# Six small moves of work between the stages of a two-layer sequence model

## The diff under test

- The seven empty matmuls of `keep_warm` in front of and behind the first matmul are gone.
- Between the two stores of the last block, the first pair's next 16 tokens and the second pair's first 112 tokens are loaded. What is left for behind the last store is 16 tokens of each. The second pair was loaded as a whole behind the last store.
- The feed-forward weights of layer 0 were loaded behind pair 12's records. They are now loaded in four parts, one behind each of the pairs 12 to 15. Those of layer 1 are loaded in the same order as four parts.
- The determinants' factors (`de`, `phi`) are computed by GpSimd (`enter`), behind its group 11, not by VectorE.
- `scale` works on a whole group in one call of 128x1024, where it was two of 128x512.
- In attention, a pair's query projection is issued behind the long scores, ahead of the values, where it was behind the turn of the long slot.

```diff
-        keep_warm(WARM[0])
         pe.wait_ge(s["row_loaded"], 16)
         pe.matmul(SPREAD[:], ones_le[0:1, :], dw_row).then_inc(s["dw_spread"], 1)
-        keep_warm(WARM[1])
...
             for q, n in LAST_PIECES if i == NBLK - 1 else ((0, STEPS),):
+                if q > 0:
+                    sp.wait_ge(stored[(NBLK - 2) % RINGX], 16 * len(range((NBLK - 2) % RINGX, NBLK - 1, RINGX)))
+                    load_tokens(sp, rec_ring(m), scratch["psi"], 0, SOONER, STEPS, loaded[slot_of(0)])
+                    load_tokens(sp, rec_ring(m), scratch["psi"], 1, 0, SOONER + STEPS, loaded[slot_of(1)])
                 sp.wait_ge(s["rec"], CHAIN * (STEPS * i + q + n))
...
-        dve.wait_ge(s["de_loaded"], 16)
-        dve.wait_ge(s["abT_taken"], 3)
-        dve.tensor_scalar(de[:, 1], de[:, 0], feL[:, 0:1], None, ALU.mult).then_inc(s["de"], 1)
-        dve.wait_ge(s["de"], 1)
         dve.wait_ge(rec, CHAIN * P)
         dve.wait_ge(s["low"], P // SPAN)
-        for row in range(2):
-            dve.tensor_tensor(phi[:, row].rearrange("p (c n) -> p c n", n=N), entry(P - 1)[:, row],
-                              de[:, row].unsqueeze(1).broadcast_to([P, 2, N]), ALU.mult).then_inc(s["phi"], 1)
...
+        def enter():
+            pool.wait_ge(s["de_loaded"], 16)
+            pool.wait_ge(s["abT_taken"], 3)
+            pool.tensor_scalar(de[:, 1], de[:, 0], feL[:, 0:1], 1.0, ALU.mult, ALU.mult).then_inc(s["de"], 1)
+            pool.wait_ge(s["de"], 1)
+            pool.wait_ge(s["rec"], CHAIN * P)
+            pool.wait_ge(s["low"], P // SPAN)
+            for row in range(2):
+                pool.tensor_tensor(phi[:, row].rearrange("p (c n) -> p c n", n=N), entry(P - 1)[:, row],
+                                   de[:, row].unsqueeze(1).broadcast_to([P, 2, N]), ALU.mult).then_inc(s["phi"], 1)
         for g in range(WEIGHED):
+            if g == SUMMED + 2:
+                enter()
...
-            if n == 0:
-                load_tokens(sp, rec, scratch["psi"], n, SOONER, P - SOONER, loaded[slot_of(n)])
+            if n <= 1:
+                load_tokens(sp, rec, scratch["psi"], n, SOONER + STEPS, STEPS, loaded[slot_of(n)])
             else:
                 load_tokens(sp, rec, scratch["psi"], n, 0, P, loaded[slot_of(n)])
-            if n == PAIRS - 4:
+            if n >= PAIRS - 4:
                 sp.wait_ge(s["prod"], 2 * HG)
-                load_ffn(sp, ffn_weights(m, 0), ins, 0, k.ffn_loaded[0])
+                load_ffn(sp, ffn_weights(m, 0), ins, 0, k.ffn_loaded[0], n - (PAIRS - 4))
...
-        def scale(q):
-            g, u = divmod(q, 2)
+        def scale(g):
             dve.wait_ge(fs["rn"], 2 * (g // 4) + 2)
             dve.wait_ge(fs["weighed"], g + 1)
-            if q >= 2:
-                dve.wait_ge(s["prod"], q - 1)
-            own = rn[:, g // 4 % 2, g % 4, u * 4 * G4:(u + 1) * 4 * G4]
-            dve.tensor_tensor(SCALED[u][:].rearrange("p (a n) -> p a n", n=N), m["bc"][:, q].rearrange("p (a n) -> p a n", n=N),
-                              own.unsqueeze(2).broadcast_to([P, 4 * G4, N]), ALU.mult).then_inc(s["scaled"], 1)
+            if g >= 1:
+                dve.wait_ge(s["prod"], 2 * g)
+            own = rn[:, g // 4 % 2, g % 4]
+            dve.tensor_tensor(k.banks[:, 2:4].rearrange("p u (a n) -> p (u a) n", n=N),
+                              m["bc"][:, 2 * g:2 * g + 2].rearrange("p u (a n) -> p (u a) n", n=N),
+                              own.unsqueeze(2).broadcast_to([P, 8 * G4, N]), ALU.mult).then_inc(s["scaled"], 1)
...
-            dve.wait_ge(s["scaled"], q + 1)
+            dve.wait_ge(s["scaled"], n + 1)
...
             if q % 2 == 1 and q + 1 < UNITS:
-                scale(q + 1)
-                scale(q + 2)
+                scale(q // 2 + 1)
...
             scores(g, LONG)
+            if 2 <= g < PAIRS - 1:
+                project_q(g + 1)
             if g >= 2:
                 values(g - 2)
...
             if g > 0:
                 turn(g - 1, LONG)
-            if 2 <= g < PAIRS - 1:
-                project_q(g + 1)
```

More of the change, by code:

```diff
@@ L44 @@
 LATE_SUMS = (3, 7, 10)
-WARM = (5, 2)
 TINY = 1e-37
@@ L445, in convolve @@
                 mm.then_inc(s["raw"], 1)
-        def keep_warm(calls):
-            for _ in range(calls):
-                pe.matmul(GATE[1][:, 0:P], k.ident[:], k.ident[:])
         def project_gate(c):
@@ L772, in _ @@
         sp.wait_ge(s["x"], TILES)
-        load_ffn(sp, ffn_weights(m, 1), ins, 1, k.ffn_loaded[1])
+        for part in range(4):
+            load_ffn(sp, ffn_weights(m, 1), ins, 1, k.ffn_loaded[1], part)
     @block.tensor
@@ L1008, in products @@
             if q % 2 == 0:
-                dve.wait_ge(loaded[slot_of(n)], 16 * (n // RL + 1 + (n % RL == 0)))
-            dve.wait_ge(s["scaled"], q + 1)
+                dve.wait_ge(loaded[slot_of(n)], 16 * (n // RL + 1 + (2, 1, 0, 0)[n % RL]))
+            dve.wait_ge(s["scaled"], n + 1)
             if q == 0:
@@ L1057, in divide @@
             if t >= 2:
-                dve.wait_ge(s["scaled"], HG * (t - 1))
+                dve.wait_ge(s["scaled"], HG // 2 * (t - 1))
             divisors(dve, m, rn[:, t % 2], t, fs["rn"], 2 * t)
@@ L1064, in _ @@
         scale(0)
-        scale(1)
         sums(SUMMED + 1)
@@ L1175, in scale_w3, with load_ffn @@
     pool.tensor_tensor(w["w3"], w["w3"], w["s3"].unsqueeze(1).broadcast_to([P, KH, D]), ALU.mult).then_inc(k.w3_scaled[layer], 1)
-def load_ffn(sp, w, ins, layer, loaded):
+def load_ffn(sp, w, ins, layer, loaded, part):
     f = {n: ins[f"f{layer}_{n}"] for n in ("w1", "w2", "h1", "h2", "w3", "s12", "s3")}
[L1180 to L1186, removed]
+    if part == 0:
+        for j, n in enumerate(("w1", "w2")):
+            sp.dma_start(w["w12"][:, j], f[n]).then_inc(loaded, 16)
+        sp.dma_start(w["s12"], f["s12"]).then_inc(loaded, 16)
+    elif part < 3:
+        sp.dma_start(w["h12"][:, part - 1], f[("h1", "h2")[part - 1]].rearrange("(c p) o -> p c o", p=P)).then_inc(loaded, 16)
+    else:
+        sp.dma_start(w["w3"], f["w3"].rearrange("(c p) o -> p c o", p=P)).then_inc(loaded, 16)
+        sp.dma_start(w["s3"], f["s3"].rearrange("(a d) -> a d", a=1).broadcast_to([P, D])).then_inc(loaded, 16)
 def attention_weights(m):
```

## What the kernel has to compute

```python
x = x + scan_mixer(layernorm(x))     # 32 heads, 32 states
x = x + ffn0(layernorm(x))           # 128 -> 512 -> 512 -> 512 -> 128
x = x + attention(layernorm(x))      # 16 heads of 64, causal
x = x + ffn1(layernorm(x))

# scan_mixer, per token t, head h, state n:
proj  = x @ W_in.T
value = silu(conv(value_raw))
bc    = value @ W_bc.T               # Bz, Bx, Cz, Cx, each divided by its norm
S = 1 / (1 + dt * k + dt * dt * A)
z = S * (z - dt * A * s + dt * Bz * u)
s = s + dt * z + dt * Bx * u
y = Cz . z + Cx . s
```

## Where the time went without the edit

| what | value |
|---|---|
| median of 3 runs | 302.69 us (301.24 to 303.55) |
| the profiled execution | 302.04 us |
| its span, slowest core (core 0) | 300.3 us; the others 294.2 to 299.5 us |
| granted TensorE clock, mean | 0.988 on core 0, 0.993 to 0.999 on the others |
| busy: PE, VectorE (DVE), ScalarE (ACT), GpSimd (POOL) | 273.6, 204.3, 176.7, 151.4 us |
| stages of core 0: scan, mixing, attention and the rest | 17.4 to 77.8, 81 to 165, from 165 us |

### One profiled run, no edit

One profiled execution on the slowest core, in us unless ns is written; L12 is line 12 of the kernel. 1 busy time (PEld: TensorE's weight loads), 2 busy tenths in 40 slices (PEclk: granted clock), 3 DMA queues, 4 the chain that ended last, 5 costly groups with the idle time before them and its releaser, 6 DMA issues.

```text
span 300.3 us, 5642 instructions; the slowest of 8 cores (294.2 to 300.3 us)
## 1 busy us (share of the span) xinstructions
PE 273.6 (91%) x1859; PEld 176.7 (59%) x1859; DVE 204.3 (68%) x677; ACT 176.7 (59%) x355; POOL 151.4 (50%) x220
## 2 busy tenths in 40 slices
PE   6899999999959798898968999999998999989994
PEld 4544334444415565666646788888445554668884
DVE  4299999999979699999693433005588778865200
ACT  2467877788853975666636545236566665644521
POOL 1376698899757798889688300000024443350000
PEclk9999999999996999999999999999999999999999
DMA  3992243336559764778990029100000000000000
GB/s 80 287 299 112 97 195 124 133 141 196 211 146 295 214 184 134 211 215 292 283 304 9 2 67 325 25 2 1 0 0 2 0 0 2 0 4 0 2 0 17
DMA packets 27125, 34.65 MB, mean 115 GB/s; under 512 B 2518, under 2 KB 22486, under 8 KB 25559
## 3 DMA queue, kind: packets, MB, share of 16 engines
q1 hardware_dynamic: 26824, 34.16, 35.8%
q10 hardware_dynamic: 272, 0.13, 0.1%
HBM read 25.68 MB, written 8.60 MB: 114 GB/s over the span
## 4 chain that ended last, share of the span: by engine, by line
PE 43%; DVE 26%; POOL 15%; issue 7%; ACT 5%; DMA 3%; DVEq 0%; POOLq 0%; SPq 0%; ACTq 0%
PE banks L1339 14%; DVE banks L419 8%; DVE banks L416 6%; POOL det L1132 5%; DVE ring L422 5%; PE banks L1553 4%; PE banks L1537 3%; POOL wide L1133 2%; POOL early L1133 2%; PE banks L1298 2%; PE banks L1527 2%; POOL early L1108 2%; POOL wide L1108 2%; PE banks L1500 2%; PE banks L266 2%
## 5 line engine op out<-in xcount | busy, mean ns | idle before, releaser
L266 PE MATMUL banks<-wide,valueT 128*128 128x512 f32 x128 | 59.4, 610 | 0.0
L1867 POOL TENSOR_SCALAR pr<-pr,rs,sg 128x512 f32<-128x512 f32 (+1 forms) x32 | 20.9, 663 | 72.3 <-DVE rs L1759 72.3
L1018 DVE TENSOR_TENSOR det<-banks,ring 128x1024 f32<-128x1024 f32 x32 | 38.3, 1219 | 9.3 <-DMA ring<-psi 5.1
L266 PEld LDWEIGHTS banks<-wide,valueT 128*128 128x128 f32 x128 | 24.4, 196 | 31.4 <-issue 30.9
L907 ACT COPY early<-banks 128x512 f32<-128x512 f32 x32 | 19.0, 594 | 29.2 <-PE banks L788 28.9
L419 DVE SCALAR_TENSOR_TENSOR banks<-ring,beta,banks 128x64 f32<-128x64 f32 x128 | 35.6, 278 | 0.0
L693 POOL TENSOR_TENSOR spare<-spare 128x512 f32<-128x512 f32 (+3 forms) x40 | 27.5, 687 | 8.0 <-ACT spare L290 5.6
L416 DVE TENSOR_TENSOR banks<-banks,bc 128x64 f32<-128x64 f32 x128 | 29.1, 227 | 1.6 <-DVE ring L422 0.8
L1339 PE MATMUL banks<-bc 128*128 128x256 f32 x128 | 28.6, 380 | 0.0
L1132 POOL TENSOR_TENSOR det<-det 128x256 f32<-128x256 f32 x32 | 23.4, 732 | 9.3 <-DVE det L1018 9.3
L422 DVE TENSOR_TENSOR ring<-ring,banks 128x64 f32<-128x64 f32 x128 | 27.4, 214 | 0.0
(11 more groups left out here) (244 smaller groups left out, 561.9 us busy)
## 6 DMA issues: line engine op xcount, KB each, us to landing
ring<-psi SPq DMA_DIRECT2D x15, 768.0 KB, 7.8
psi<-ring SPq DMA_DIRECT2D x7, 1024.0 KB, 4.0
wide<-in_w_bc SPq DMA_DIRECT2D x4, 1024.0 KB, 10.1
bc<-in_f_h SPq DMA_DIRECT2D x2, 1024.0 KB, 9.9
wide<-in_f_h SPq DMA_DIRECT2D x2, 1024.0 KB, 8.6
psi<-ring SPq DMA_DIRECT2D x2, 512.0 KB, 3.6
bc<-in_wkv SPq DMA_DIRECT2D x1, 1024.0 KB, 10.9
bc<-in_f_w SPq DMA_DIRECT2D x3, 256.0 KB, 6.1
```

Source lines behind the costliest of these rows:

```text
L266: mm = pe.matmul(k.bank[6 - g % 2 * 2 + u][:], m["valueT"][:, c, t * P:(t + 1) * P], w_bc[:, c, o:o + 4 * HN], start=(c == 0), stop=(c == 1))
L1018: dve.tensor_tensor(pp[:, q % 2].rearrange("p (i b k c n) -> p i b k c n", b=2, k=2, c=2, n=N), sc.unsqueeze(4).broadcast_to([P, G4, 2, 2, ...
L1867: pool.tensor_scalar(row, row, rs[:, g % 2, sl, h:h + 1], sg[:, sl, hd:hd + 1], ALU.mult, ALU.mult).then_inc(s["scaled"], 1)
```

## Expected

Stages with different limits: TensorE at the start and in attention, VectorE in the scan, VectorE and GpSimd in mixing. 302.7 - 1.2 - 0.4 - 2.4 + 1.2 - 1.3 = 298.6, called 299.0 us for leaks; range 296.4 to 302.2.

## Measured

Slower: a run takes 0.82% more time than it did.

The changed kernel takes 304.09 us (median of 18 runs; the kernel before 302.27 us beside it). The ratio is 1.0082, with a 95% interval of 1.0062 to 1.0102: slower by 0.8%, where a gain of 1.2% was forecast. The profiled execution's span is 302.4 us on core 1, the slowest; the others take 297.9 to 301.6 us.

What follows compares the result with a forecast made beforehand.

Steps and rivals of the forecast that it cites:

- the hand-over: Wait from scan to mixing: half-size load lands somewhat earlier, though 784 KB of loads precede the last store; 0.4 us gained.
- the sentence on the other side: Strongest no-gain case: scaling costs 0.2 us on all 15 pairs, last store 1.5 us later, start gives nothing; 303.5 us.
- The start: First microseconds: without empty calls, transposes could end near 6.95 us, not 8.88; 1.2 of 1.9 us counted as gained.
- The weights: Mixing stage: feed-forward weights loaded in parts no longer stand ahead of a pair's records (2.68 us wait); 2.4 us gained.
- The merged scaling: Mixing stage: two overlaps lost, one call's overhead regained; about 0.15 us a pair, partly hidden; 1.2 us lost.
- Attention: Attention: a query projection fills TensorE's 0.30 us idle ahead of the values, in five rounds; 1.3 us gained.
- The factors: Before mixing: moving them to GpSimd frees 2.1 us on VectorE, which the wait for first records swallows; no gain counted.
- the four terms: The sum without the hand-over: start 1.2, weights 2.4 and attention 1.3 us gained, merged scaling 1.2 us lost.

## Afterwards

### Why the prediction was wrong

Forecast were 299.0 us, with a range of 296.4 to 302.2, and a gain of over 1% as the likeliest; measured were 304.09 us against 302.27.

**The main cause** is the second pair's records, loaded between the last two stores. The first products of the mixing stage wait for the last store of records and for the load behind it, and 768 KB (96 + 672) now stand in front of that store in the same queue. It landed 6.5 to 8.0 us after its issue over the cores, where it had taken 2.9 to 4.3 us, and the first products came 14.7 us behind the end of the scan on the slowest core, where it was 10.0. With both early loads put back behind the store and all else changed, the kernel took 299.11 us (ratio to the kernel before 0.9883, where the changed kernel has 1.0082: about 6.0 us); with the loads alone added to the kernel before, it was 1.75% slower; with only the first pair's 96 KB in front of the store, it took 298.93 us. With 384 KB in front, the store took 4.8 to 6.3 us: the delay follows the bytes. The second pair's load had cost 0.25 us of waiting on the slowest core where it stood, and at most 0.62 us on any.

**The step that failed** is "I count 0.4 us" for the hand-over: a loss of 4.7 us on the slowest core was priced as a gain of 0.4 us. The prediction saw the loads ahead of the last store (it put them at 784 KB; they are 768), and granted 1.5 us to them only in the sentence on the other side. It also took the smaller load behind the store to land earlier, and on the slowest core it did not: 4.36 us for 96 KB, 4.33 us for 192 KB. The trace of before gave a warning: a load of 768 KB issued behind the last store, with only 192 KB in front of it, took 5.1 to 7.9 us to land over the cores, so a store behind such a load was at risk of losing more than the few tenths that were counted. Two more costs came with it that had no term. On two cores, the slowest among them, the last store was issued 0.6 and 1.1 us behind its data, because the loads first wait for the store before. And TensorE, idle for 4.6 to 8.5 us until the first products, came back at a granted clock of 0.50 on all cores, where four had escaped it: four passes took 3.62 us on core 1, which had taken 1.88 there. The slowest core of the kernel before had paid that already, so this second cost was new only on the four cores that had escaped it.

The Trainium skill says in "DMA: Bandwidth & Descriptors", section "Queues, rings and completion order", that each DMA engine takes the descriptors of one issuing engine's ring in order. The traces agree: with the same loads issued straight behind the last store, the store landed in 3.7 to 5.0 us, and the small load behind them, of 96 KB, took 4.3 to 7.7 us.

**The start** was right: 1.2 us were counted for leaving the empty calls out, and the scan starts 1.2 us earlier on the slowest core, 1.0 to 2.0 us over the cores. That it did not pay the full 1.9 us everywhere shows in the trace: the transposes now wait for VectorE's rows, which are complete at 7.00 us on the slowest core, and end at 7.53 us. No run left the empty calls out and nothing else.

**The weights** were right in kind: 2.4 us were counted for loading the feed-forward weights in parts, and the wait of 2.68 us for a late pair's records is gone, on all cores. No run did this part alone. In the changed kernel with scaling put back to two calls, so with the weights still in parts, the round of two pairs in which that wait had stood takes 8.8 us on every core, where it took 10.8 us on the slowest core before and 9.3 to 11.3 us over the cores. So it is worth about 2 us on the slowest core; by the medians of the cores the whole mixing stage gained only 0.4 us (69.05 against 69.4), partly because VectorE's second round got longer on the four cores that had kept full clock before (9.7 to 10.3 us, where it was 8.8).

**The merged scaling** was right in its sign, and its size lies somewhere between what was counted and twice that: 1.2 us were counted as lost, and with scaling as two calls again the kernel was 2.5 us faster by the ratios (0.9998 against 1.0082), 1.65 us of it in the mixing stage by the medians of the cores. The price of a pair, 0.15 us from the overlaps alone, was too small. The trace shows a VectorE call that needs the one just in front start not at its end but 0.09 to 0.13 us behind it, so a pair loses 0.09 + 0.09 us of overlap and 0.13 + 0.09 us of gaps, and wins back about 0.05 us: 0.35 us, as in the 3.81 us from one pair's products to the next, against 3.46 us with two calls. That the term came near all the same is owed to its other half, that the loss would be partly hidden: in every second pair VectorE waits for GpSimd anyway, and a steady round of two pairs got longer by only 0.12 us (8.88 against 8.76).

**Attention** was half of what was counted: 0.6 us on every core instead of 1.3. A round went from 6.42 to 6.25 us. The idle 0.30 us ahead of the values is gone, but the query projection (L1509 before, L1515 after) takes 0.63 us of the chain in its new place where it took 0.43. The chain of the kernel before, core 0, one round from values (L1553) to values:

```profile
236.11 1.52 PE banks L1553 x16
...
242.53 1.52 PE banks L1553 x16
244.05 1.02 PE banks L1537 x8
245.07 0.43 PE banks L1509 x2
```

The chain of the kernel after, core 1, has only TensorE in it now:

```profile
241.69 0.86 PE banks L1506 x2
242.55 0.63 PE banks L1533 x4
243.18 0.59 PE banks L1543 x4
243.77 1.06 PE banks L1533 x4
244.83 0.63 PE banks L1515 x2
245.46 1.45 PE banks L1559 x16
246.91 1.02 PE banks L1543 x8
247.94 0.86 PE banks L1506 x2
```

Why the projection takes 0.2 us more there was not tried.

**The factors**, moved from VectorE to GpSimd, were given no term, as VectorE's wait for the first records would swallow the 2.1 us. That wait was read on the slowest core, where it was 2.20 us. On cores 1, 3, 4 and 7 of the kernel before it was 0.12 us at most, so there a gain was possible. The move was not run by itself, and what it is worth stays open.

**The rest of the sum** came out near its forecast, in part by luck. Without the hand-over the four terms add up to a gain of 3.7 us, and the changed kernel with both early loads put back gained 1.17%, about 3.5 us (2.2 to 4.9 by its interval). But attention gave half of its term, and the hand-over, which should then have stayed as it was, took 8.9 us instead of 10.0 on the slowest core, as the last load landed in 2.96 us there and not in 4.33.

### What to carry to other kernels

A load that is moved early must be priced by what it stands in front of in its queue, and in bytes. Here a load whose wait had cost 0.25 us on the slowest core cost about 6 us ahead of a store that the next stage waits for, and behind that store it delayed the next small transfer instead. Before two calls are merged, look whether the merged call needs the call in front of it or is needed by the one behind it: here independent calls of VectorE overlapped by 0.09 us, and dependent ones left a gap of 0.09 to 0.13 us.

### What the runs showed of the hardware that was not expected

- The landing time of a 512 KB store by the load bytes issued right in front of it, over the eight cores: 3.4 to 3.9 us (96 KB), 4.8 to 6.3 us (384 KB), 6.5 to 8.0 us (768 KB); with none 2.9 to 4.4 us.
- A load of half the size did not land in half the time: behind the last store 192 KB took 3.1 to 4.3 us in the kernel before, and 96 KB took 2.9 to 4.6 us in the kernel after.
- VectorE, 128x1024 in float32: an independent next call started about 0.09 us ahead of the recorded end of the one in front, a dependent one 0.09 to 0.13 us behind it.
- TensorE came back at a granted clock of 0.50 from a wait of 8.47 us, and at 1.00 from one of 1.76 us, at the same place of the program.
